# Two-layer FFN block on eight cores: squares before rounding, two sums on GpSimd, three Toeplitz reads for four, and the last head's convolution in two groups

## The diff under test

- The shifted rows of heads 1 and 2 come in one transfer, which carries the gap between them as well; `T_AT` says where each head starts in `t_raw` and `t_lo`.
- The last head's sums are made in two groups, in two banks: position blocks 0 and 1, then 2 and 3. Lag blocks 0 and 1 are loaded for both. Each group is masked and split as it is done, and the first gate and up products take the lower position blocks of both halves first. The eight filler matmuls ahead of them are gone.
- The low parts of heads 0 to 2 move from VectorE to GpSimd, as do the two products of `dq` with the weights' mean.
- Block 1's squares on ScalarE come ahead of its rounding, not behind.
- ScalarE copies block 0's input from PSUM into `v_f`, and GpSimd adds block 0's Gelu to it (two half rows). VectorE keeps the sums of block 1. Block 0's store waits for GpSimd, and is still queued ahead of block 1's.

```diff
@@ -70,12 +70,14 @@
-TOEPLITZ = [(h, slice(0, L)) for h in range(HPC)]
+TOGETHER = [(0, 1), (1, 3), (3, 4)]
+T_AT = [0, L, L + KROW, 2 * L + KROW]
-BUSY_WRITE, BUSY_READ, BUSY_MASK = 11, 22, 8
+BUSY_WRITE, BUSY_READ = 11, 22
+LOWER, UPPER = slice(0, KB // 2), slice(KB // 2, KB)
...
@@ -209,6 +211,7 @@
     Z = [bank[0], bank[1]]
     GU = [bank[2], bank[3]]
     CONV = [bank[2], bank[3], bank[4], bank[5]]
+    LAST_SUMS = [bank[5], bank[6]]
     ROWS = [bank[4], bank[5]]
     TD = [bank[6], bank[7]]
     PK, WSUM, IDLE = bank[7], bank[5], bank[0]
...
@@ -282,6 +286,12 @@
         if c < TWO_AHEAD:
             return range(c + 1, c + 2)
         return range(c + 2 - (c == TWO_AHEAD), min(c + 3, SLOT_A))
+
+    def lag_high(h, d):
+        return t_hi[:, h, block(d)]
+
+    def lag_low(h, d):
+        return t_lo[:, T_AT[h] + d * P:T_AT[h] + (d + 1) * P]
 
     def by_head(t):
         return t.rearrange("p k (h b) -> p k h b", b=BATCH)
@@ -309,10 +319,11 @@
                          k_f[:].rearrange("a r (h b) -> a (r h) b", b=NB)).then_inc(kern_in, 16)
             sp.wait_ge(kern_zero, 16)
             sp.wait_ge(kern_in, 16)
-            for i, (h, at) in enumerate(TOEPLITZ):
-                sp.dma_start(t_raw[:, h, at], bass.AP(tensor=kern.tensor, offset=h * KROW + at.start,
-                                                      ap=[[COPIES, P // COPIES], [HPC * KROW + 1, COPIES], [1, at.stop - at.start]])).then_inc(in_t[i], 16)
-            for i in range(len(TOEPLITZ)):
+            for i, (first, end) in enumerate(TOGETHER):
+                run = (end - first - 1) * KROW + L
+                shifted_rows = bass.AP(tensor=kern.tensor, offset=first * KROW, ap=[[COPIES, P // COPIES], [HPC * KROW + 1, COPIES], [1, run]])
+                sp.dma_start(t_raw[:, T_AT[first]:T_AT[first] + run], shifted_rows).then_inc(in_t[i], 16)
+            for i in range(len(TOGETHER)):
                 sp.wait_ge(in_t[i], 16)
             for n in range(EARLY, RING):
                 load_slot(n)
@@ -327,7 +338,7 @@
             for n in range(SLOT_1 + 5, SLOTS):
                 load_slot(n)
             for t in range(TB):
-                sp.wait_ge(sum_done, 2 * t + 2)
+                sp.wait_ge((sum0_done, sum_done)[t], 2)
                 sp.dma_start(out[t], o_f[:, t]).then_inc(out_done, 16)
             sp.wait_ge(out_done, 16 * TB)
 
@@ -389,6 +400,20 @@
             pool.wait_ge(coef_parts, 1)
             part(v_part[:], v_part[:], u_part[:], ALU.add).then_inc(coef_parts, 1)
 
+            for h in range(HPC - 1):
+                y, y_high, y_low = (by_head(t[:])[:, :, h] for t in (y_f, y_hi, y_lo))
+                pool.wait_ge(y_high_done, h + 1)
+                pool.tensor_tensor(y_low, y, y_high.bitcast(F32), ALU.subtract).then_inc(y_low_done, 1)
+
+            for t in range(TB):
+                pool.wait_ge(cc_done, t + 1)
+                part(dq[:, t:t + 1], am[:, t:t + 1], wm[:], ALU.mult).then_inc(dq_weighted, 1)
+            pool.wait_ge(z_kept, 1)
+            for i in range(2):
+                at = half_row(i)
+                pool.wait_ge(gelu_done, i + 1)
+                part(o_f[:, 0, at], v_f[:, 0, at], y_b[:, 0, at], ALU.add).then_inc(sum0_done, 1)
+
         @blk.tensor
         def _(pe):
             def mm3(out_ap, st_hi, st_lo, mv_hi, mv_lo, start, stop):
@@ -429,36 +454,51 @@
 
             a_hi4, a_lo4 = by_head(a_hi[:]), by_head(a_lo[:])
             pe.wait_ge(xr_lo, 1)
-            arrivals = {(h, at.start): i + 1 for i, (h, at) in enumerate(TOEPLITZ)}
-            for h in range(HPC):
+            for h in range(HPC - 1):
                 sums = CONV[h][:, 0:KB * BATCH].rearrange("p (k b) -> p k b", b=BATCH)
 
-                def lag_block(d, blocks_of_t, x, ready, stop=False):
-                    if (h, d * P) in arrivals:
-                        pe.wait_ge(ready, arrivals[h, d * P])
-                    return pe.matmul(sums[:, d:KB], blocks_of_t[:, h, block(d)], x[:, 0:KB - d, h],
-                                     start=(d == 0 and x is a_hi4 and blocks_of_t is t_hi), stop=stop, skip_group_check=True)
-
+                pe.wait_ge(t_high, h + 1)
                 for d in range(KB):
-                    lag_block(d, t_hi, a_hi4, t_high)
-                    lag_block(d, t_hi, a_lo4, t_high)
+                    pe.matmul(sums[:, d:KB], lag_high(h, d), a_hi4[:, 0:KB - d, h], start=d == 0, stop=False, skip_group_check=True)
+                    pe.matmul(sums[:, d:KB], lag_high(h, d), a_lo4[:, 0:KB - d, h], start=False, stop=False, skip_group_check=True)
+                pe.wait_ge(t_low, h + 1)
                 for d in range(KB):
-                    last = lag_block(d, t_lo, a_hi4, t_low, d == KB - 1)
+                    last = pe.matmul(sums[:, d:KB], lag_low(h, d), a_hi4[:, 0:KB - d, h], start=False, stop=d == KB - 1, skip_group_check=True)
                 last.then_inc(conv_done, 1)
 
-            def gate_up(n, c, mv_hi, mv_lo, halves=None):
+
+            for ks, place in zip((LOWER, UPPER), LAST_SUMS):
+                for lag_part, ready, xs in ((lag_high, t_high, (a_hi4, a_lo4)), (lag_low, t_low, (a_hi4,))):
+                    pe.wait_ge(ready, HPC)
+                    for d in range(ks.stop):
+                        at = max(d, ks.start)
+                        for x in xs:
+                            last = pe.matmul(place[:, (at - ks.start) * BATCH:(ks.stop - ks.start) * BATCH].rearrange("p (k b) -> p k b", b=BATCH),
+                                             lag_part(HPC - 1, d), x[:, at - d:ks.stop - d, HPC - 1],
+                                             start=(d == 0 and x is a_hi4 and ready is t_high),
+                                             stop=(d == ks.stop - 1 and ready is t_low), skip_group_check=True)
+                last.then_inc(last_sums_done, 1)
+
+            def gate_up(n, c, mv_hi, mv_lo):
 
                 for w in range(2):
                     if n == SPLIT:
                         pe.wait_ge(first_low, 1) if w == 0 else pe.wait_ge(w_lo_done[0], n + 1)
                     for k in range(KB):
-                        if halves is not None and w == 0 and k % (KB // 2) == 0:
-                            pe.wait_ge(halves, k // (KB // 2) + 1)
                         at = block(w * KB + k)
                         last = mm3(gu_bank(c, w), high(n, at), low(n, at), mv_hi[:, k], mv_lo[:, k],
                                    w == 0 and k == 0, k == KB - 1)
                 return last
 
+            def first_gate_up():
+                pe.wait_ge(y_low_done, HPC - 1)
+                for i, ks in enumerate((range(KB)[LOWER], range(KB)[UPPER])):
+                    pe.wait_ge(y_split, i + 1)
+                    for w in range(2):
+                        for k in ks:
+                            at = block(w * KB + k)
+                            last = mm3(gu_bank(0, w), high(0, at), low(0, at), y_hi[:, k], y_lo[:, k], w == 0 and k == 0, k == KB - 1)
+                return last
 
             def down0(c, channel_blocks=range(KB)):
                 pe.wait_ge(w_lo_done[1], c + 1)
@@ -471,13 +511,12 @@
                     elif c == NC0 - 1:
                         last.then_inc(y_done, 1)
 
-            keep_busy(IDLE, BUSY_MASK)
             for c in range(NC0):
                 if c != SPLIT:
                     pe.wait_ge(w_lo_done[0], c + 1)
                 if c >= 2:
                     pe.wait_ge(mul_done, c - 1)
-                gate_up(c, c, y_hi, y_lo, y_split if c == 0 else None).then_inc(gu_done, 1)
+                (first_gate_up() if c == 0 else gate_up(c, c, y_hi, y_lo)).then_inc(gu_done, 1)
                 if 2 <= c < NC0 - 2:
                     down0(c - 2)
 
...
@@ -682,8 +721,8 @@
 
             loaded(BY_ACT)
             high_part(BY_ACT, 0)
-            for i in range(HPC):
-                toeplitz_high(i)
+            for h in range(HPC):
+                toeplitz_high(h)
             for h in range(HPC - 1):
                 mask_high(h)
             scaled_part(BY_ACT, down_blocks).then_inc(w_dn_scaled, 1)
@@ -787,13 +826,17 @@
             squares(0)
             root_mean(0)
 
+            act.wait_ge(am_done, TB)
+            squares(1)
             act.wait_ge(cc_done, TB)
             for i in range(2):
                 at = half_row(i)
                 act.activation(v_f[:, 1, at], Z[1][:, at], ACT.Copy, scale=cc[:, 1:2], bias=MAGIC).then_inc(v_done, 1)
-            squares(1)
             root_mean(1)
             act.activation(warm[:], epsb[:], ACT.Gelu)
+            act.wait_ge(qb_done, 1)
+            act.wait_ge(x1z_done, 1)
+            act.activation(v_f[:, 0], Z[0][:], ACT.Copy).then_inc(z_kept, 1)
             for i, (t, at) in enumerate(LAST_ROWS):
                 act.wait_ge(yb_done, i + 1)
                 act.activation(y_b[:, t, at], y_b[:, t, at], ACT.Gelu).then_inc(gelu_done, 1)
@@ -994,25 +1037,24 @@
             low_part(0, 1)
             low_part(BY_ACT, 0)
 
```

(89 more changed lines are left out.)

## The computation

```python
# x: [64, 32, 512]
def cond0(u):                       # long convolution along the 512 positions, per head
    K = 2 * einsum('hn,hnl->hl', Ct, exp(dtA * arange(512))).real
    y = irfft(rfft(u, 1024) * rfft(K, 1024))[..., :512] + u * D
    return y * (arange(512) < length)            # length per batch entry
def ffn0(x):                        # 512 -> 1792 -> 512, weights scaled by 128x128 blocks
    return linear(silu(linear(x, w1)) * linear(x, w3), w2)
def cond1(x):                       # 512 -> 1376 -> 512, with low-rank terms picked per batch entry
    gate, up = lora(x, W_gate), lora(x, W_up)
    return lora(silu(gate) * up, W_down)
def ffn1(x):
    xn = x * rsqrt(mean(x * x) + eps)
    xq = clip(round(xn * s), -128, 127) / s      # s = 127 / max|xn|, per token
    wq = clip(round(W * v), -1, 1) / v           # v = 1 / mean|W|
    return x + gelu(xq @ wq.T + b)
x = x + ffn0(cond0(x))
x = x + ffn1(cond1(x))              # the second x is the sum of the first line
```

## Where the time went without the edit

| what | value |
|---|---|
| median of 3 runs | 179.98 us (178.04 to 180.1) |
| profiled execution, its own time | 178.44 us |
| its span on the slowest core | 176.7 us (cores 173.8 to 176.7) |
| TensorE busy | 166.4 us (94%) |
| VectorE, ScalarE, GpSimd busy | 128.0, 110.4, 5.8 us |
| granted TensorE clock | 0.994 to 1.0 of full speed on all cores |
| one issue of a shifted-row transfer (SyncE queue), time to landing | 0.60 us, 4.5 to 6.5 us |
| GpSimd memset of 128x512 bf16 | 0.52 us |
| store of one output block, from issue to landing | 2.0 us |

### Its profile

One profiled execution on the slowest core, in us unless ns is written; L12 is line 12 of the kernel. 1 busy time (PEld: TensorE's weight loads), 2 busy tenths in 40 slices (PEclk: granted clock), 3 DMA queues, 4 the chain that ended last, 5 costly groups with the idle time before them and its releaser, 6 DMA issues.

```text
span 176.7 us, 3755 instructions; the slowest of 8 cores (173.8 to 176.7 us)
## 1 busy us (share of the span) xinstructions
PE 166.4 (94%) x1261; PEld 151.2 (86%) x1262; DVE 128.0 (72%) x256; ACT 110.4 (63%) x228; POOL 5.8 (3%) x30
## 2 busy tenths in 40 slices
PE   6768998999999999999999999999999999999980
PEld 1223498999999999999999999999999999998770
DVE  3789676878999997963699966696666677104584
ACT  3549455688599999977484775516654856315172
POOL 3540000000000000000000000000000000000000
PEclk9999999999999999999999999999999999999999
DMA  2572819999965557787299999635730000000003
GB/s 27 127 301 66 213 22 278 273 314 319 361 208 182 178 184 237 267 267 271 69 313 284 269 336 344 244 98 221 265 127 0 4 0 0 0 0 2 4 0 119
DMA packets 6372, 30.00 MB, mean 170 GB/s; under 512 B 1362, under 2 KB 1618, under 8 KB 4690
## 3 DMA queue, kind: packets, MB, share of 16 engines
q1 hardware_dynamic: 5922, 27.67, 49.4%
q10 hardware_dynamic: 432, 2.10, 3.4%
HBM read 29.22 MB, written 0.54 MB: 169 GB/s over the span
## 4 chain that ended last, share of the span: by engine, by line
PE 68%; DMA 11%; DVE 8%; issue 5%; ACT 4%; SPq 1%; DVEq 0%; ACTq 0%
PE bank L395 23%; PE bank L397 23%; PE bank L396 23%; DMA w_raw<-w 5%; DMA t_raw<-kern 4%; DVE w_raw L862 2%; DVE w_low L871 1%; DMA kern<-k_f 1%; SPq L313 1%; DMA par_sb<-par 1%; ACT w_raw L620 1%; DVE exp_f L821 1%; ACT y_b L799 1%; ACT v_f L793 0%; DVE exp_mag_f L821 0%
## 5 line engine op out<-in xcount | busy, mean ns | idle before, releaser
L871 DVE TENSOR_TENSOR w_low<-w_raw,w_high 128x512 fp32r<-128x512 f32 (+3 forms) x53 | 58.4, 1115 | 12.5 <-ACT w_high L637 12.2
L637 ACT ACTIVATE w_high<-w_raw 128x512 fp32r<-128x512 f32 (+3 forms) x53 | 50.0, 967 | 5.0 <-DVE w_raw L862 3.1
L395 PE MATMUL bank<-y_hi,w_high 128*128 128x256 f32 x112 | 31.7, 283 | 0.6 <-DVE y_lo L1015 0.5
L397 PE MATMUL bank<-y_hi,w_low 128*128 128x256 f32 x112 | 31.5, 281 | 0.0
L396 PE MATMUL bank<-y_lo,w_high 128*128 128x256 f32 x112 | 31.5, 281 | 0.0
L395 PE MATMUL bank<-a_hi,w_high 128*128 128x256 f32 x104 | 29.3, 281 | 0.0
L397 PE MATMUL bank<-a_hi,w_low 128*128 128x256 f32 x104 | 29.2, 281 | 0.0
L396 PE MATMUL bank<-a_lo,w_high 128*128 128x256 f32 x104 | 29.2, 280 | 0.0
L698 ACT ACTIVATE h_hi<-act_f 128x256 fp32r<-128x256 f32 x25 | 10.3, 412 | 21.2 <-DVE act_f L1045 21.2
L395 PEld LDWEIGHTS bank<-y_hi,w_high 128*128 128x128 f32 x112 | 21.1, 189 | 1.0 <-issue 1.0
L397 PE MATMUL bank<-h_hi,w_low 128*128 128x256 f32 x78 | 21.9, 281 | 0.0
(11 more groups left out here) (176 smaller groups left out, 288.3 us busy)
## 6 DMA issues: line engine op xcount, KB each, us to landing
w_raw<-w SPq DMA_DIRECT2D x11, 1152.0 KB, 7.8
w_raw<-w SPq DMA_DIRECT2D x12, 768.0 KB, 8.6
w_raw<-w ACTq DMA_DIRECT2D x2, 768.0 KB, 10.8
t_raw<-kern SPq DMA_DIRECT2D x4, 256.0 KB, 5.5
w_raw<-wa SPq DMA_DIRECT2D x1, 1024.0 KB, 6.2
w_t<-wq SPq DMA_DIRECT2D x1, 1024.0 KB, 14.7
x_r<-x_rev ACTq DMA_DIRECT2D x1, 512.0 KB, 6.3
x_n<-x_nat SPq DMA_DIRECT2D x1, 512.0 KB, 17.0
```

Source lines behind the costliest of these rows:

```text
L395: pe.matmul(out_ap, st_hi, mv_hi, start=start, stop=False, skip_group_check=True)
L397: return pe.matmul(out_ap, st_lo, mv_hi, start=False, stop=stop, skip_group_check=True)
L637: act.activation(high(n, cols), raw(n, cols), ACT.Copy).then_inc(w_hi_done[part], 1)
L871: dve.tensor_tensor(low(n, cols), raw(n, cols), high(n, cols).bitcast(F32), ALU.subtract).then_inc(w_lo_done[part], 1)
```

## Expected

TensorE was taken to bound the kernel, busy 166.4 of 176.7 us. 179.98 - 0.3 (start) + 0.15 (end) gave about 179.8 us; given three earlier times spreading from 178.04 to 180.1, it said 179.6 us, range 177.7 to 180.9.

## Measured

Change in run time: +0.66%.

The changed kernel took 179.81 us (median of 20 runs, 179.15 to 183.71) against 178.80 us for the kernel before (20 runs). The ratio estimated from the single runs is 1.0066, with a 95% interval of 1.0044 to 1.0089 (the two medians alone give 1.0056), so it is about 1.2 us slower (0.0066 of 178.8).

A forecast was written before the change was run, and what follows sets the result against it.

The forecast's parts named there:

- the first store leaves just ahead of the second: End: with GpSimd's two sums at an estimated 0.6 us each, block 0's store goes just before block 1's; end counted +0.15 us.
- The step on the arithmetic of the end: End: table load about 0.4 us sooner, ScalarE's copy makes Gelus begin about 0.15 us later, last sum ends about as before.
- The step on GpSimd's sums: End: GpSimd's two sums of block 0 estimated at 0.6 us each, from its 0.52 us memset.
- The mechanism named for the other side: End: if GpSimd needs over 1.5 us per sum, block 0's store holds back block 1's: about 2 us more, 182 us.
- The step on the start: Start: earlier weight loads and masking during the last head's sums bring the first gate product forward; counted -0.3 us.
- the weights' slack: Start: weights said to leave TensorE only 0.2 us of slack, so weight loads and first gate product must move together.

## Review

### Why the prediction was wrong

**Which way.** It forecast 179.6 us, a little under the 179.98 us then known, from a gain of 0.3 us in the start and a loss of 0.15 us at the end. The measured 179.81 us is near that number by luck: the 179.98 us, from three runs, lay 1.2 us above the 178.80 us of twenty. Against these the change is slower, by a ratio of 1.0066 (1.0044 to 1.0089), about 1.2 us.

**The main cause** is the end of the kernel: from the start of block 1's largest value to the end of the span 10.02 us pass on the mean core, and 9.18 us before, 0.84 us more, and every core is longer there. Over the compared runs the mean core's span was 176.92 us in the changed kernel and, beside the experiments, 175.96 us in the kernel before, so the end is most of the difference. With block 0's sums on VectorE again, the fillers back and two empty waits more on SyncE the kernel took 0.9986 of the time before (0.9948 to 1.0024), with an end of 8.98 us.

**The step that failed most: "the first store leaves just ahead of the second", for +0.15 us.** The stores left 0.87 us apart, and from their first packet to the last 1.9 to 2.5 us passed instead of 1.5 to 1.6 us. The reason lies at the other end of the kernel. With three transfers for four, SyncE's stream is one issue and one wait shorter, and an instruction fetch of 8,192 bytes that used to come 2.6 to 3.4 us behind the issue of the last weight load, near 130 us, comes 0.8 to 1.2 us behind the first packet of the stores. With the changed start alone and the old end the end took 9.76 us; with the changed end alone and the old start 9.48 us, the stores 0.45 us apart; with two waits that wait for nothing added to the changed kernel 9.51 us, and the fetch was back at its old place. So this fetch costs 0.5 to 0.6 us of the 0.84 us. The Trainium skill, page "Runtime: NRT & Kernel Launch", section "Instruction fetch mechanics", says that an engine refills its instructions by its own DMA and that crossing a block's boundary is mostly hidden, and gives blocks of 16 KiB. Here the packet has 8 KB, and beside the last stores the crossing is not hidden: the end is 10.02 us with it and 9.51 us without.

**The step on the arithmetic of the end.** ScalarE's copy of block 0 was said to make the Gelus begin 0.15 us later, and the last sum to end about where it did. On core 6 the Gelus began 4.29 us behind the start of block 1's largest value, and 4.54 us before; the table load in front of them came 0.72 us earlier, where 0.4 us were counted. So the last sum ended 0.45 us sooner, and it did not help, as the stores decide.

**The step on GpSimd's sums: 0.6 us each.** They took 0.73 us each, where VectorE takes 0.42 us. The mechanism named for the other side, block 0's store queued behind GpSimd, is real, though at a smaller price than the 2 us given there: the changed end alone is 0.30 us longer than the old one. The first store left 6.33 us behind the start of block 1's largest value with GpSimd's sums, 5.94 us with VectorE's, and 6.14 us before. In the six profiled kernels with no fetch beside the stores the span ended 3.0 to 3.3 us behind the first store's issue on every core, whether the second left 0.45 or 0.64 us behind it, so the first store's time is what counts; with the fetch it was 3.5 to 3.9 us. Without the fetch and with the sums on VectorE the end was 8.98 us, against 9.51 us without the fetch and with GpSimd's sums: GpSimd costs about 0.5 us. The rest of the edited end, squares first among it, is then worth 0.2 us (9.18 less 8.98), so that part of the idea was right; no run has the squares alone. The Trainium skill, page "GPSIMD Engine Reference", section "Elementwise — side-by-side cycle accounting", gives 1.96 times VectorE's time for an f32 add of 2,048 elements; the rows here give 1.7 times (0.73 by 0.42) at 256.

**The step on the start: -0.3 us.** The weight loads began at 23.46 us on the mean core, and at 23.47 us before: no gain in these two profiles. The first gate product began at 28.17 us on the mean of the seven cores other than core 2, and at 27.89 us before, where single cores lay between 26.8 and 28.5 us. On these seven cores the lower half of the last head was split 0.6 us before GpSimd's third low part ended; these parts take 0.73 to 0.93 us each on core 6, and TensorE stands idle for 0.4 to 0.5 us until the last of them is done. So the masking under the running sums gained nothing. Core 6, where the product came 0.84 us earlier, was not typical. The 0.2 us taken as the weights' slack is a wait for VectorE's product of gate and up; no row shows that slack. With the changed start alone the mean core of all compared runs took 1.06 us longer than before, of which 0.58 us lay at the end: the start, its fillers gone, lost about 0.5 us there. In the changed kernel itself the same difference is 0.1 us (0.96 less 0.84), so the size of that loss stays open; a gain of 0.3 us shows in neither.

**What the prediction left out: the fillers.** It counted nothing for taking away the eight matmuls ahead of the first gate product. In the kernel before, taking them away alone gave 1.0061 (1.0031 to 1.0092). Without them the granted clock fell to half for about 3 us around the first gate product on four cores of the changed kernel's profile (a fifth fell earlier). Over all compared runs a core's mean clock was under 0.99 in 71 of 384 cores without the fillers, and in 17 of 824 with them; in the changed kernel such cores took 177.69 us on average and the others 176.76 us. The slowest of eight cores sets the time, so a loss on one or two is enough. In the changed kernel the fillers alone did not bring the time back (1.0054), though they brought back the clock (3 of 88 cores under 0.99): with them the gate product begins 0.6 us behind GpSimd's last low part, without them 0.25 us. What share of the 1.2 us beyond the end's 0.84 us is theirs is therefore not settled by the ratios of single repairs, whose intervals are about 0.6% wide; that the three together leave no loss above 0.24% is.

### What to carry to other kernels

Look at the last stores as closely as at the last arithmetic: here the sums ended 0.45 us sooner and the kernel's end came 0.8 us later. When a change takes instructions out of a queue, look in the DMA view for where that queue's instruction fetch now falls; if it falls beside the last transfers, an empty wait may move it away. Before a filler is removed as idle work, compare the granted clock behind it on all cores, not only on the slowest one.

### What the runs showed of the hardware that was not expected

- The place of one 8 KB instruction fetch is worth 0.5 to 0.6 us at the end: with it beside two stores of 256 KB the second was issued 0.87 us behind the first, without it 0.45 us when its data were ready, and the packets of both took 1.9 to 2.5 us against 1.5 to 1.6 us. That a fetch delays the issue itself is argued; the runs show only that they come and go together. The packet itself starts 0.8 to 1.1 us behind the second issue, so it is not its transfer that holds that issue back.
- The clock fell on some cores and not on others with the same wait: cores 3, 6 and 7 of the changed kernel kept full clock across 0.5 us of idleness before the first gate product, cores 1, 4 and 5 did not.
